# A two-layer graph network: norms and table rows moved to ScalarE, a reload moved to ScalarE's DMA queue, a subtraction moved to GpSimd

## The diff under test

It has five parts.

1. Table stage: VectorE makes six of each seven table rows (four before), ScalarE one; GpSimd subtracts to make the third bf16 part.
2. First pass, norms: the statistics of both layer norms of a block, made on VectorE by two special instructions and an addition, become three activations on ScalarE (a copy and a square, each with an accumulated sum, and the root with eps as its bias). The sign of `mean` is negated with it.
3. First pass, rows: the three normalised rows of a block (`xhat`, `ffn`, `row`) become activations on ScalarE with a scale and a bias; VectorE makes the bias by a product of one column.
4. Offsets of the woven work are set anew; the sorting's steps lie 8 apart (6 before).
5. The reload of `X`, `f1` and `f2` is issued from ScalarE's queue; the last relation pair is loaded one block earlier; several semaphores are merged.

```diff
@@ table stage
-                    sp.wait_ge(s_trow, 4 * (c + 1))
-                    sp.wait_ge(s_arow, 3 * (c + 1))
+                    sp.wait_ge(s_trow, ROWS_V * (c + 1))
+                    sp.wait_ge(s_arow, (7 - ROWS_V) * (c + 1))
...
+            for i in range(NB):                                # gpsimd
+                pool.wait_ge(s_mid, i + 1)
+                pool.tensor_tensor(parts_t[:, i, DW + 1 + D:TW], rest[:, i % 3, :], parts_t[:, i, DW + 1:DW + 1 + D],
+                                   ALU.subtract).then_inc(s_part, 1)
...
-            for i in range(NB + 2):                            # vector
-                if i < NB and i % 7 < 4:
+            for i in range(NB + 1):
+                if i < NB and i % 7 < ROWS_V:
...
-                if i >= 2:
-                    dve.wait_ge(s_mid, i - 1)
-                    v.tensor_tensor(parts_t[:, i - 2, DW + 1 + D:TW], rest[:, (i - 2) % 3, :], parts_t[:, i - 2, DW + 1:DW + 1 + D],
-                                    ALU.subtract).then_inc(s_part, 1)
+            dve.wait_ge(s_arow, (7 - ROWS_V) * NB // 7)
+            v.scalar_tensor_tensor(less[:, :], mean[:, :], -1.0, rstd[:, :], ALU.mult, ALU.mult).then_inc(s_scaled, 1)
...
             def first_pass():
-                dve.wait_ge(s_arow, 21)
+                dve.wait_ge(s_part, NB)
@@ sync
-                for c in {NB - 1: (0, 1), NB: (2, 3), NB + 1: (4, 5), NB + 2: (6,)}.get(b, ()):
+                for c in {NB - 1: (0, 1), NB: (2, 3), NB + 1: (4, 5, 6)}.get(b, ()):
...
-            for c in range(NB // 7):
-                sp.dma_start(X[:, 7 * c:7 * c + 7, :],
-                             x1_d.rearrange("(b p) d -> p b d", p=P)[:, 7 * c:7 * c + 7, :]).then_inc(s_xl, 16)
-            sp.dma_start(f1, w1.rearrange("(t p) n -> p t n", p=P)).then_inc(s_fw, 16)
-            sp.dma_start(f2, w2.rearrange("(t p) n -> p t n", p=P)).then_inc(s_fw, 16)
@@ tensor, offsets
-                            if t == CYCLE * (r - 1) + 20 + 6 * i:
+                            if t == CYCLE * (r - 1) + 20 + 8 * i:
                                 rank_ones(RB * r + i)
-                            if t == CYCLE * (r - 1) + 22 + 6 * i:
+                            if t == CYCLE * (r - 1) + 24 + 8 * i:
                                 rank_tri(RB * r + i)
...
@@ scalar
-                    for m in at(t, 52):
-                        deviation2(m)
-                    for m in at(t, 43):
-                        deviation1(m)
-                    for m in at(t, 40):
+                    for m in at(t, 31):
+                        normed(m)
+                    for m in at(t, 42):
                         embed_norm(m)
+                    for m in at(t, 44):
+                        deviation(m, s_var1, s_std1)
+                    for m in at(t, 47):
+                        ffn_input(m)
+                    for m in at(t, 54):
+                        deviation(m, s_var2, s_std2)
+                    for m in at(t, 57):
+                        table_row(m)
...
+            def normed(b):
+                act.wait_ge(s_xr[b % XR], 16 * (b // XR + 1))
+                if b >= 1:
+                    act.wait_ge(s_feat, b)
+                nc.scalar.activation(xhat, xr[:, b % XR, :], ACT.Identity, scale=rstd[:, b:b + 1],
+                                     bias=less[:, b:b + 1]).then_inc(s_xhat, 1)
+            def deviation(b, ready, done):
+                act.wait_ge(ready, b + 1)
+                some = 2 * (2 * b + (ready is s_var2)) + 1
+                nc.scalar.activation(junk, xr[:, b % XR, :], ACT.Copy, scale=-1.0 / D,
+                                     accum_out=mean[:, b:b + 1]).then_inc(s_dev, 1)
+                act.wait_ge(s_dev, some)
+                nc.scalar.activation(junk, xr[:, b % XR, :], ACT.Square, bias=mean[:, b:b + 1],
+                                     accum_out=sm1[:, b:b + 1]).then_inc(s_dev, 1)
+                act.wait_ge(s_dev, some + 1)
+                nc.scalar.activation(rstd[:, b:b + 1], sm1[:, b:b + 1], ACT.Sqrt, scale=1.0 / D, bias=eps[:, :]).then_inc(done, 1)
+            def ffn_input(b):
+                act.wait_ge(s_shift1, b + 1)
+                if b >= 1:
+                    act.wait_ge(s_ffn_tp, b)
+                nc.scalar.activation(ffn, xr[:, b % XR, :], ACT.Identity, scale=rstd[:, b:b + 1],
+                                     bias=moved_by[:, 0:1]).then_inc(s_ffn, 1)
+            def table_row(b):
+                act.wait_ge(s_shift2, b + 1)
+                if b >= 2:
+                    act.wait_ge(s_rowd[b % 2], 16 * (b // 2))
+                nc.scalar.copy(row[:, b % 2, D:W], degu[:, b:b + 1].broadcast_to([P, W - D]))
+                nc.scalar.activation(row[:, b % 2, 0:D], xr[:, b % XR, :], ACT.Identity, scale=rdeg[:, b:b + 1],
+                                     bias=moved_by[:, 1:2]).then_inc(s_row, 1)
...
             def second_pass():
...
                 act.wait_ge(s_idx, 1)
+                act.wait_ge(s_split, PAIRS)
+                for k in range(XR):
+                    act.wait_ge(s_x1d[k], 16 * len(range(k, NB, XR)))
+                for c in range(NB // 7):
+                    act.dma_start(X[:, 7 * c:7 * c + 7, :],
+                                  x1_d.rearrange("(b p) d -> p b d", p=P)[:, 7 * c:7 * c + 7, :]).then_inc(s_xl, 16)
+                act.dma_start(f1, w1.rearrange("(t p) n -> p t n", p=P)).then_inc(s_w, 16)
+                act.dma_start(f2, w2.rearrange("(t p) n -> p t n", p=P)).then_inc(s_w, 16)
@@ vector, the work left of norms and rows
-                link(v.scalar_tensor_tensor(rows, embed[:, 1, :], ssq[:, b:b + 1], rows, ALU.mult, ALU.add))
-                spread(b, rows, 0).then_inc(s_var1, 1)
-
-            def ffn_input(b):
+                v.scalar_tensor_tensor(rows, embed[:, 1, :], ssq[:, b:b + 1], rows, ALU.mult, ALU.add).then_inc(s_var1, 1)
+
+            def ffn_shift(b):
                 dve.wait_ge(s_std1, b + 1)
                 if b >= 1:
-                    dve.wait_ge(s_ffn_tp, b)
+                    dve.wait_ge(s_ffn, b)
                 link(v.reciprocal(rstd[:, b:b + 1], rstd[:, b:b + 1]))
-                v.tensor_scalar(ffn, xr[:, b % XR, :], mv[:, 0:1], rstd[:, b:b + 1], ALU.subtract, ALU.mult).then_inc(s_ffn, 1)
+                v.tensor_tensor(moved_by[:, 0:1], mean[:, b:b + 1], rstd[:, b:b + 1], ALU.mult).then_inc(s_shift1, 1)
...
```

More of the change, by code:

```diff
@@ L50 @@
 XR = 3
+ROWS_V = 6
 THIRDS = 3
 HALF = -(-NB // 2)
+WEIGHTS = 3 + 32 + 8 + 3
 TC4 = 12
@@ L246, in program @@
         o += 2 * W
+        junk = arena[:, o:o + D]
+        o += D
         old0 = arena[:, o:o + W]
@@ L357, in program @@
         o += HT * D
-        assert o + 320 <= 11404
+        assert o <= 11404
         late = typ[:, :].bitcast(F32)
@@ L392, in program @@
         mv = sb("mv", [P, 4])
+        moved_by = sb("moved_by", [P, 2])
+        eps = sb("eps", [P, 1])
         ssq = sb("ssq", [P, NB])
@@ L448, in program @@
         s_w = sem("s_w")
-        s_gw = sem("s_gw")
         s_oh = sem("s_oh")
@@ L456, in program @@
         s_edges = sem("s_edges")
-        s_kneg = sem("s_kneg")
         s_wt = sem("s_wt")
@@ L475, in program @@
         s_old = sem("s_old")
+        s_xhat = sem("s_xhat")
         s_feat = sem("s_feat")
@@ L481, in program @@
         s_norm = sem("s_norm")
+        s_dev = sem("s_dev")
         s_var1 = sem("s_var1")
         s_std1 = sem("s_std1")
+        s_shift1 = sem("s_shift1")
         s_ffn = sem("s_ffn")
@@ L489, in program @@
         s_std2 = sem("s_std2")
+        s_shift2 = sem("s_shift2")
         s_row = sem("s_row")
@@ L540, in program @@
         s_y = sem("s_y")
-        s_fw = sem("s_fw")
         s_hits = sem("s_hits")
@@ L614, in _ @@
             sp.dma_start(src_n, src.rearrange("(p e) -> p e", e=PER)).then_inc(s_src, 16)
-            sp.dma_start(rel_sb[0:RP, :, 0:D], rel.rearrange("(k p) d -> p k d", k=RK)).then_inc(s_gw, 16)
-            sp.dma_start(gw[:, 0:D], gate_w.broadcast_to([P, D])).then_inc(s_gw, 16)
-            sp.dma_start(gb[:, :], gate_b.rearrange("(o d) -> o d", o=1).broadcast_to([P, 1])).then_inc(s_gw, 16)
+            sp.dma_start(rel_sb[0:RP, :, 0:D], rel.rearrange("(k p) d -> p k d", k=RK)).then_inc(s_w, 16)
+            sp.dma_start(gw[:, 0:D], gate_w.broadcast_to([P, D])).then_inc(s_w, 16)
+            sp.dma_start(gb[:, :], gate_b.rearrange("(o d) -> o d", o=1).broadcast_to([P, 1])).then_inc(s_w, 16)
             sp.dma_start(X[:, 0:NB - 1, :], x[0:(NB - 1) * P, :].rearrange("(b p) d -> p b d", p=P)).then_inc(s_x, 16)
@@ L892, in _ @@
                     continue
-                pe.wait_ge(s_kneg, 1)
+                pe.wait_ge(s_wc, 1)
                 for m in range(3):
@@ L1004, in first_pass @@
                     rank_tri(i)
-                for t in range(STEPS + 50):
+                for t in range(STEPS + 54):
                     b, w = t // WINS, t % WINS
@@ L1016, in first_pass @@
```

(83 more changed lines are left out.)

## The computation

```python
ln = lambda x: (x - x.mean(-1)) / sqrt(x.var(-1) + 1e-5)
# x: 6250 x 256 float32; 206250 edges (src, dst) sorted by dst; 500 edge types
h = ln(x)                                  # layer 0: graph part
msg = ((h @ W1)[src] + (h[src] * h[dst]) @ W2) / sqrt(deg[src] * deg[dst])
e = leaky_relu(where(in_cnt > 0, h @ W1 + segment_sum(msg, dst), 0) + b, 0.01)
x = x + e / max(norm(e), 1e-12)
x = x + ln(x) @ weight.T + bias            # layer 0: feed-forward
h = ln(x)                                  # layer 1: graph part with one relation per edge
m = clifford_linear(h[src] * rel[etype], msg_w, msg_b) * sigmoid(rel[etype] @ gate_w.T + gate_b) * norm
x = x + clifford_linear(h + segment_sum(m, dst), upd_w, upd_b)
h = ln(x)                                  # layer 1: top half of the rows through a GELU FFN
s = h @ wr + br; sel = top (n // 2 - 1) of s
x = x + h;  x[sel] += (gelu(h[sel] @ w1 + b1) @ w2 + b2) * s[sel]
```

## Baseline

| | before |
|---|---|
| time, median of 3 runs | 4163.27 |
| the profiled execution: its own time / span | 4159.61 / 4157.9 |
| busy share of the span: PE, DVE, ACT, POOL | 88%, 73%, 22%, 40% |
| first pass, 800 to 1100: PE, DVE, ACT busy, granted clock | 285.72, 273.05, 95.71, 0.98 |
| border of the passes, 1860 to 1920: PE, DVE, POOL busy, granted clock, DMA share | 22.15, 23.20, 23.10, 0.72, 0.59 |
| second pass, 3000 to 4000: PE, DVE, POOL busy, gathers | 915.99, 597.34, 757.69, 795 |
| end, 4000 to 4158: PE, DVE, POOL busy, gathers | 106.59, 83.69, 48.65, 51 |
| DVE in 900 to 1200, mean of one: statistics L1926, their aggregate L1927, + eps L1928 | 428 ns, 182 ns, 153 ns |
| DVE in 900 to 1200, mean of one 128x256 row: L1906, L1943, L1959 | 408 ns, 413 ns, 413 ns |
| ACT in 900 to 1200, mean of one: 128x256 square L1412, reading its sum, square root L1419 | 418 ns, 189 ns, 204 ns |

### One profiled run, no edit

One profiled execution on the slowest core, in us unless ns is written; L12 is line 12 of the kernel. 1 busy time (PEld: TensorE's weight loads), 2 busy tenths in 40 slices (PEclk: granted clock), 3 DMA queues, 4 the chain that ended last, 5 costly groups with the idle time before them and its releaser, 6 DMA issues.

```text
span 4157.9 us, 75840 instructions
## 1 busy us (share of the span) xinstructions
PE 3657.1 (88%) x25967; PEld 2914.1 (70%) x25967; DVE 3019.8 (73%) x8780; ACT 928.7 (22%) x2252; POOL 1645.1 (40%) x1733
## 2 busy tenths in 40 slices
PE   6829999999999999985899999998999999999995
PEld 6827777777777777773577677776776776777774
DVE  8989999999999899974556656565565565565664
ACT  4053333333333333320011111111111111111111
POOL 1000000000000000004777777777777777777770
PEclk6559999999999999997999999999999999999997
DMA  5210000000000000006555555555555555555552
GB/s 164 52 66 15 19 22 18 20 19 22 19 19 20 21 20 19 22 22 181 136 135 137 136 134 138 134 135 137 134 136 136 135 137 136 133 137 134 135 134 74
DMA packets 226254, 368.22 MB, mean 89 GB/s; under 512 B 67568, under 2 KB 170240, under 8 KB 225876
## 3 DMA queue, kind: packets, MB, share of 16 engines
q0 software_dynamic: 82320, 228.41, 21.5%
q1 hardware_dynamic: 131716, 126.46, 10.5%
q10 hardware_dynamic: 11840, 8.50, 0.7%
HBM read 328.20 MB, written 35.00 MB: 87 GB/s over the span
## 4 chain that ended last, share of the span: by engine, by line
PE 40%; DVE 28%; POOL 17%; issue 9%; DMA 5%; ACT 1%; SPq 1%; DVEq 0%; POOLq 0%; ACTq 0%
POOL arena L809 17%; PE psE L967 10%; PE psE L925 6%; DMA arena<-t_d,srci 4%; PE psE L1185 4%; DVE arena L1700 3%; PE psY L952 2%; DVE arena L1619 2%; PE psT L910 2%; DVE X L1725 2%; PE psY L910 2%; PE psT L952 2%; PE psY L888 2%; DVE relw L1725 2%; PE psE L1049 1%
## 5 line engine op out<-in xcount | busy, mean ns | idle before, releaser
L809 POOL DMA_INDIRECT arena<-t_d,srci x1715 | 1633.0, 952 | 2418.1 <-issue 2365.2
L925 PE MATMUL psE<-arena 128*128 128x257 f32 x3430 | 1061.7, 391 | 98.9 <-DVE arena L1749 95.7
L967 PE MATMUL psE<-arena,X 128*128 128x256 bf16 (+1 forms) x7203 | 926.0, 274 | 0.0
L967 PEld LDWEIGHTS psE<-arena,X 128*128 128x128 bf16 x7203 | 687.8, 98 | 112.7 <-issue 0.2
L1749 DVE TENSOR_TENSOR arena<-arena,psT 128x257 f32<-128x257 f32 x858 | 349.7, 420 | 431.9 <-DMA arena<-t_d,srci 254.9
L925 PEld LDWEIGHTS psE<-arena 128*128 128x128 f32 x3430 | 537.2, 193 | 179.2 <-DVE arena L1749 83.3
L1749 DVE TENSOR_TENSOR arena<-arena,psY 128x257 f32<-128x257 f32 x857 | 350.3, 420 | 420.9 <-DMA arena<-t_d,srci 243.4
L910 PE MATMUL psT<-relw,arena 126*128 126x257 bf16 x2574 | 431.9, 276 | 17.1 <-DVE arena L1740 17.1
L910 PE MATMUL psY<-relw,arena 126*128 126x257 bf16 x2577 | 430.9, 276 | 0.0
L1700 DVE TENSOR_SCALAR arena<-iof,dstf 128x128 f32<-128x128 f32 x1715 | 364.8, 298 | 2.0 <-PE psE L925 1.6
L910 PEld LDWEIGHTS psT<-relw,arena 126*128 126x128 bf16 x2574 | 252.0, 98 | 162.3 <-DVE arena L1740 17.8
(11 more groups left out here) (336 smaller groups left out, 4491.1 us busy)
## 6 DMA issues: line engine op xcount, KB each, us to landing
arena<-types_d SPq DMA_DIRECT2D x245, 220.5 KB
arena<-t_d,srci POOLq DMA_INDIRECT x1715, 2.9
arena<-acc_d SPq DMA_DIRECT2D x98, 130.0 KB
arena<-dst_p SPq DMA_DIRECT2D x784, 1.5 KB
arena<-src_p SPq DMA_DIRECT2D x784, 1.5 KB
acc_d<-arena ACTq DMA_DIRECT2D x1, 6370.0 KB, 22.6
t_d<-arena SPq DMA_DIRECT2D x7, 910.0 KB, 4.2
t_d<-arena SPq DMA_DIRECT2D x49, 130.0 KB, 1.9
```

The source lines that it names most:

```text
L809: pool.indirect_dma_start(gath[:, n % RG, :], None, t2_d, bass.IndirectOffsetOnAxis(ap=srci[:, n:n + 1], axis=0)).then_inc(s_g[n % RG], 16)
L925: ins = nc.tensor.matmul(psE[:, b % 2, 0:DW], sel[:, n // SG % 3, k % SG, :], gath[:, n % RG, 0:DW], start=False, stop=(k == C - 1))
L967: ins = nc.tensor.matmul(bank[:, 0:wide], adj[:, b % 2, s, :], parts_t[:, s, at0:at0 + wide], start=False, stop=(s == NB - 1 and part == 2))
```

## Timing with the edit

Run time went down by 3.0%.

The changed kernel takes 4040.51 us (median of 8 runs, 4037.82 to 4043.79) against 4163.89 us (8 runs) for the kernel before: a ratio of 0.9702, 95% interval 0.9691 to 0.9712, or 123 us less.

The account below looks back on a forecast made before the run. Gathers were taken to set the second pass's pace; in the first, PE (95% busy) waited for DVE (91%). From 4163 us, 24, 45 and 10 were subtracted, giving 4084 us, range 4035 to 4135.

Parts of the forecast that it names:

- Half of PE's idle time back, 45 us: First pass: with 2.7 us of some 31 a block taken from DVE and sorting spread, half of PE's 90 us waiting returns.
- 24 us won: Second pass's start: reload on ACT's queue lets relation types come at once; of about 31 us GpSimd loses, 24 are won.
- 10 us: Table stage: a block falls from 1.24 to about 1.0 us if GpSimd's subtraction stays under 1 us; 10 us over 49 blocks.
- The way to slower: First pass: in-order ACT, held 1.6 us per norm, delays adjacency copies; +147 us instead of -45, 4276 us; slower has 0.07.

## Looking back

### Why the prediction was right and its largest term wrong

The time forecast was 4084 us, with 4035 to 4135 as the range, from three gains: 45 us in the first pass, 24 at the start of the second and 10 in the table stage. Measured were 4040.51 us, 43 less than forecast and near the lower end of the range. By the profiles the first pass gained 100.5 us, the stretch of the gathers 22.8, and the table stage lost 2.1. So the direction and the mechanism of the second pass were right, the first pass was forecast at less than half of what came, and the table stage's gain did not come.

**The main cause: the first pass, 100.5 us shorter.** TensorE waited there for results that VectorE, 91% busy, brought too late: 84 us for the sorting's scan, the features, the feed-forward input and the second norm's statistics. Two things had to go together. With the new offsets alone the kernel gained 50 us and its gathers, which follow the first pass, started 45.5 us sooner; VectorE then stood at 94%. With the offsets and VectorE relieved of norms and rows they started 98.3 us sooner, and TensorE was busy 300 of 300 us from 800 to 1100. Giving VectorE back as much work as it had lost, with all else changed, cost 67 us; putting back only the sorting's offsets, with VectorE relieved, cost 51 us. Over the pass TensorE's idle time fell from 124 to 42 us; for the same 12706 matmuls its recorded busy time fell from 1479 to 1461 us as well, and why is open.

**"Half of PE's idle time back, 45 us": the term that was mis-sized.** The 90 us of idle time agree with the 88 us in which TensorE was not busy from 310 to 1775, where the blocks' steps run; the 124 us above take in the two ends of the pass as well. So the idle time was read rightly, and so, nearly, was the work taken from VectorE: 2.7 us a block, where its busy time over the pass fell from 1438 to 1316 us, 2.5 a block. The half was a guess with no row behind it; nearly all came back. The offsets, half of the cure, got four words ("and spreads the sorting"). What could have been asked of the profile: whether anything else would hold TensorE once VectorE had 2.7 us a block to spare. A block took 31.5 us with TensorE busy 95% and VectorE 91%, so 30.0 us of TensorE's time and 28.7 of VectorE's. At TensorE's own pace VectorE would have been busy 96% before the change, but with 26.0 us only 87% after. Nothing else stood near, ScalarE being at a third. That argues for nearly all of the idle time, and a block took 29.3 us after the change.

**"24 us won" at the gathers.** The step was that GpSimd stops for 31 us because the relation types of the third group stand behind the reload on SyncE's queue, and that most of it would go. The idle time was 24.9 us, not 31: the prediction took the gather at 1944.17 for the first after the stop, and they had resumed at 1939.17. It went wholly, and the gathers took 22.8 us less from first to last. With the reload alone put back on the old queue they took 21.7 us more, with a stop of 19.15 us. The mechanism was right; that the size fits is partly luck, since a stop read too long met a discount for the reload's traffic that was not needed.

**"10 us" in the table stage: the term that failed.** Expected was 1.0 us a block instead of 1.24, if GpSimd's subtraction stays under 1 us. The 1.24 was misread: it is the distance of two neighbouring rows made by ScalarE, and over the 49 blocks the stage took 1.04 us a block. So 1.0 would have given 2 us and not 10. The condition held, with the subtraction at 662 ns, but beside it VectorE's rows went from 406 to 572 ns and its subtractions from 420 to 604 ns, and the first pass began 2.1 us later than before. With that one subtraction back on VectorE the operations took 410 and 422 ns, a block 0.97 us, and the first pass began 5.3 us sooner; the whole kernel's 4040.42 us can't be told from 4040.51. The condition named the wrong risk: not what GpSimd takes, but what it does to its neighbour. The Trainium skill, page "SBUF — State Buffer", section "Who interferes with whom", says that a VectorE instruction with two SBUF inputs contends with a GpSimd instruction that reads SBUF and that the later one waits for the earlier; the subtraction's 184 ns more agree with the contention, while no run here shows that one waits the other out in full. It adds that a VectorE `tensor_scalar` can contend too, in a two-port mode; the rows' 166 ns more would fit, but no run here shows whether they run in that mode.

**The way to slower did not open.** It was that ScalarE, in order and held 1.6 us by each norm, would bring the copies of the adjacency late. ScalarE was busy 142 of 300 us, and from 310 to 1775 TensorE waited 0.2 us for those copies.

### What to carry to other kernels

Where two engines go in step, both nearly busy, a wait need not be worth its length: removing the 35 us wait for the scan alone gave nothing, since two other waits grew from 46 to 93 us. Ask instead which engine would be the limit if all turns were far enough apart, set the offsets accordingly, and take work from that engine. Here the offsets alone gave 50 us, and relieving VectorE on top of them brought the gathers another 53 us forward; the relief without any of the new offsets was not run. Take the time of a block over the whole stage, not between two neighbours that one engine makes. And before a subtraction is handed to GpSimd, count what VectorE does at the same moment.

### What the runs showed of the hardware

GpSimd's 128x256 subtraction took 662 ns where the same one took 418 on VectorE. With it in the table stage VectorE's own operations took 40 to 44% longer on average. In the timeline those in GpSimd's pauses took 0.40 and 0.41 us, and those beside its subtractions 0.72 and 0.90 us.

The granted clock of a stretch can be recorded low without any cost that shows. From 100 to 200 us it was 0.52 in the profile before and 1.00 in the profile after, with TensorE 87% and VectorE 97% busy in both. The same counting matmuls ran there, before and then after:

```profile
L888 PE MATMUL psY<-arena 125*128 125x49 bf16 x885 | 85.1, 269 | 10.3 <-DVE arena L1619 10.0
```

```profile
L895 PE MATMUL psY<-arena 125*128 125x49 bf16 x888 | 85.4, 269 | 10.2 <-DVE arena L1671 9.9
```

269 ns each and 85 us together at 0.52, near the 1.2 GHz level, as at 1.00, the 2.4 GHz level. Why the two runs differ there, and whether the matmuls did run at two clocks, is open, and none of the 123 us comes from that stretch.
